# VectorE's route steps placed singly between the scans, residuals and statistics of a linear recurrence

## The chip, the cores and the metric

One core of a Trainium2 chip runs the whole program. The metric is device time in microseconds (us), the median of several runs. The engines are TensorE (PE; PEld is its weight load), VectorE (DVE), ScalarE (ACT), GpSimd (POOL) and SyncE (SP). Each works through its own list of instructions in order and meets the others through semaphores: an instruction waits until a counter has reached a number, and raises one when it is done. In times, L1223 is line 1223 of the kernel.

## The reference

The input is `x` of 8 sequences x 1024 positions x 128 channels in float32. Four residual blocks follow one another, each on a layer norm of x: a DeltaNet attention, a mixture of experts (8 experts, top 2), a linear recurrence, and the same mixture of experts again.

```
x = x + deltanet(layernorm(x))
x = x + moe(layernorm(x))
x = x + recurrence(layernorm(x))
x = x + moe(layernorm(x))

recurrence(y):  r, k, v = split(y @ W_rkv + b);  r = sigmoid(r);  k = exp(k)
                u1[t] = lam * u1[t-1] + k[t] * v[t];   u2[t] = lam * u2[t-1] + k[t]
                ((u1 + gamma * k * v) / (u2 + gamma * k + 1e-6) * r) @ W_o + b_o

moe(y):         logits = y @ router.T;  the two best experts e1, e2 of each token
                weights = their softmax, normalised over the two
                sum over the two of weight * (gelu(y @ w_fc[e] + b_fc[e]) @ w_proj[e] + b_proj[e])
```

## The kernel before

The 8192 tokens lie in SBUF as `x`, 128 partitions by 64 blocks of 128 channels. The change lies in the third part, the recurrence, which also prepares the last mixture of experts: `linrec_vector` on VectorE, `linrec_scalar` on ScalarE, `linrec_tensor` on TensorE, and a loop on GpSimd. All of them run over b = 0 to 8 (GpSimd to 9), in which group b of 8 blocks goes through the recurrence (b < 8), group b - 1 gets its residual and its second layer norm, and group b - 2 is routed. Route groups count on from the first mixture, so that group b has the route number g = 8 + b.

One iteration b of VectorE is, in this order:

- `next_rows(b + 1)`: adds the two halves of the first mixture's results (`rs` or `hidf`, L1178), adds that to x (L1179), and takes mean and variance of the 8 blocks (`variances`: 8 bn_stats L750, 8 bn_aggr L754, shift L756, rstd L757). The last raises `l_var`.
- `residual(b - 1)`: adds the recurrence's output from PSUM to x in two halves (L1189), each behind `l_out`.
- `route_variances(8 + b - 1)`: the same statistics of the new x, ends with `moe_var`.
- `choose(8 + b - 2)`: copies the logits `lg` from PSUM (waits for `moe_lg`), takes the two best (L928, L931), their difference `dlt` (for ScalarE's tanh), a one-hot `oh` and the `hit` table (for TensorE's ranks).
- `denominator(b)`: the scan of u2 (L1199), the carried last column, and u2 + gamma k (L1202), which raises `l_den`.
- `weigh(8 + b - 2)` and `place(8 + b - 2)`: the two weights (from the tanh) go into `ysc`; the ranks become slots, `slot_u` (L971), which raises `moe_slot`.
- `numerator(b)`: k times v from PSUM (L1209), the scan of u1 (L1214), its carry and u1 + gamma kv (L1216).
- `ratio(b)`: waits for `l_inv` (ScalarE's exp(-ln u2)), one Newton step (L1223, L1224), the quotient (L1225) and the product with r (L1229), which raises `l_xT`.

`Chain` is how VectorE orders dependent instructions: `mark` lets an instruction raise the engine's own semaphore and returns its number, `wait` waits for such a number, and `link` does both at once, so that the next instruction waits for this one.

The others in iteration b, in order. ScalarE: the two halves of output b - 1 (L1537), `rows(b + 1)` (waits for `l_rstd`, 8 normalisations L1282), `turned(b + 1)` (two copies L1516), `route_tanh` (L1398), `route_rows(8 + b - 1)` (waits for `moe_rstd`, 8 normalisations L1282 into `ysc`), `inverse(b)` (waits for `l_den`; Ln L1550 and Exp L1553, each with a table load, raises `l_inv`), `route_turned` (L1394) and `gates(b + 1)`. TensorE: `project(b - 1)` (L1897, waits for `l_xT`), `back(b - 1)` (L1904, raises `l_out`), `front(b + 1)` (L1880), `route_ranks(8 + b - 2)` (L1761, L1762), `inputs(b + 1, 0)` (L1889), `route_turn(8 + b - 1)` (L1744), `inputs(b + 1, 1)`, and `route_logits(8 + b - 1)` (L1752), which waits for `moe_slot` of the group before.

GpSimd computes `rstd ** -0.5` and the scaled shift (`power`, L623 and L624), and sends each routed group to the experts' buffer `xs` in 16 indirect DMAs, two for each `send` (L651). Its order:

```python
            for b in range(B + 2):
                if b >= 3:
                    for n in range(4, 6):
                        send(B + b - 3, n)
                if b + 1 < B:
                    linrec_power(b + 1)
                if b >= 3:
                    for n in range(6, BPB):
                        send(B + b - 3, n)
                if 1 <= b <= B:
                    route_power(B + b - 1)
                if 2 <= b <= B:
                    for n in range(4):
                        send(B + b - 2, n)
```

`linrec_power` waits for `l_var` and raises `l_rstd`; `route_power` waits for `moe_var` and raises `moe_rstd`; `send` waits for `moe_slot`. The second mixture of experts starts when SyncE has loaded its first rows from `xs`, for which it waits until all sends of the route groups up to number 13 have landed (group 13 is placed in iteration 7).

## Time and profile before

| | before |
|---|---|
| median of 3 runs | 1388.56 us (1386.71 to 1389.43) |
| the profiled execution | span 1388.4 us, no further time around it |
| VectorE busy | 1099.2 us, 79% |
| TensorE busy | 992.2 us, 71% |
| GpSimd busy | 788.6 us, 57% |
| ScalarE busy | 718.3 us, 52% |

Busy times are means over four parts with different limits. The recurrence lies between about 816 us (the last sends of the first mixture's results) and 1090 us (the first load of the second mixture's rows). The page's chain of work that ended last, over the whole span, is TensorE 29%, VectorE 27%, GpSimd 16%.

### The profile page before, as it was taken

What the parts mean: (1) busy time and instruction counts of PE and PEld (TensorE: products, weight loads), DVE (VectorE), ACT (ScalarE), POOL (GpSimd) and SP (SyncE); (2) the same over time, 40 slices, a digit from 0 to 9 for tenths busy, and PEclk for the clock granted to TensorE, in tenths of its full rate; (3) what the DMA queues carried; (4) which work ended last, traced back from release to release, by engine and by line L of the source; (5) the groups of instructions that cost most, each with busy time, mean ns of one, the idle gap of its engine ahead of it and who ended that gap; (6) DMA issues with size and microseconds to landing.
All of it is one profiled execution on the core that took longest, in us unless ns stands there. A gap on an engine that the chain in (4) does not pass through costs nothing.

```text
span 1388.4 us, 33048 instructions
## 1 busy us (share of the span) xinstructions
PE 992.2 (71%) x11963; PEld 727.7 (52%) x11963; DVE 1099.2 (79%) x3207; ACT 718.3 (52%) x1534; POOL 788.6 (57%) x670
## 2 busy tenths in 40 slices
PE   5547768678786555699999945655554599999960
PEld 2214455445555444588878832333333388878850
DVE  1487899989989885699788845898988689788845
ACT  3444354452534121567777736665664467777740
POOL 3332157666665516567777651267777747777650
PEclk9777769596876656699999976776676699999985
DMA  5101001111111102369788831112111659778839
GB/s 136 47 23 45 29 27 58 38 47 44 64 59 32 56 3 103 124 236 296 266 271 288 277 116 61 60 61 69 37 39 43 216 194 301 252 269 285 282 106 350
DMA packets 78624, 184.32 MB, mean 133 GB/s; under 512 B 16735, under 2 KB 44826, under 8 KB 68224
## 3 DMA queue, kind: packets, MB, share of 16 engines
q1 hardware_dynamic: 51280, 142.04, 30.7%
q0 software_dynamic: 17280, 35.70, 7.3%
q10 hardware_dynamic: 9904, 4.49, 1.2%
q8 instruction: 96, 1.57, 0.5%
q14 instruction: 64, 0.52, 0.1%
HBM read 131.20 MB, written 52.79 MB: 133 GB/s over the span
## 4 chain that ended last, share of the span: by engine, by line
PE 29%; DVE 27%; POOL 16%; issue 13%; ACT 7%; DMA 5%; SPq 1%; POOLq 0%; DVEq 0%; ACTq 0%
POOL xs L651 6%; POOL res L701 6%; PE ps L1605 5%; DMA res<-orow,idt 2%; POOL rn L634 2%; PE ps L1825 2%; PE ps L1827 2%; PE ps L1826 2%; PE ps L1837 2%; PE ps L1839 2%; PE ps L1838 2%; DVE prod L828 2%; DVE t_p L832 1%; PE ps L1643 1%; ACT ysc L1282 1%
## 5 line engine op out<-in xcount | busy, mean ns | idle before, releaser
L701 POOL DMA_INDIRECT res<-orow,idt x284 | 295.6, 1041 | 128.5 <-issue 79.8
L651 POOL DMA_INDIRECT xs<-ysc,slot_u x256 | 282.0, 1102 | 132.5 <-issue 72.8
L1140 DVE TENSOR_TENSOR hidl<-hidf,hidh 128x512 fp32r<-128x512 f32 (+1 forms) x320 | 198.5, 637 | 18.4 <-ACT hidh L1467 12.8
L1465 ACT ACTIVATE hidf<-ps,wb 128x512 f32<-128x512 f32 (+1 forms) x320 | 198.8, 656 | 4.7 <-PE ps L1827 3.9
L1825 PE MATMUL ps<-yTh,wb 128*128 128x512 f32 (+1 forms) x320 | 127.0, 397 | 0.0
L1837 PE MATMUL ps<-hidh,wb 128*128 128x512 f32 (+1 forms) x320 | 124.7, 390 | 0.0
L1826 PE MATMUL ps<-yTl,wb 128*128 128x512 f32 (+1 forms) x320 | 119.6, 374 | 0.0
L1827 PE MATMUL ps<-yTh,wb 128*128 128x512 f32 (+1 forms) x320 | 119.6, 374 | 0.0
L1839 PE MATMUL ps<-hidh,wb 128*128 128x512 f32 (+1 forms) x320 | 117.8, 368 | 0.0
L1838 PE MATMUL ps<-hidl,wb 128*128 128x512 f32 (+1 forms) x320 | 117.4, 367 | 0.0
L1475 ACT ACTIVATE out_t<-ps,wb 128x512 f32<-128x512 f32 (+1 forms) x80 | 51.4, 642 | 116.3 <-PE ps L1839 116.3
L623 POOL TENSOR_TENSOR rstd<-rstd,neg_half 128x8 f32<-128x8 f32 x16 | 27.4, 1710 | 145.9 <-DVE rstd L757 145.9
L634 POOL TENSOR_TENSOR rn<-ss,neg_half 128x64 f32<-128x64 f32 x8 | 86.0, 10746 | 33.7 <-DVE ss L781 33.7
L1467 ACT ACTIVATE hidh<-ps,wb 128x512 fp32r<-128x512 f32 (+1 forms) x160 | 103.3, 645 | 0.0
L641 POOL TENSOR_TENSOR ro<-ro,neg_half 128x16 f32<-128x16 f32 x16 | 49.4, 3085 | 75.1 <-DVE ro L903 75.0
L1889 PE MATMUL ps<-lin,w_rkv 128*128 128x512 f32 x96 | 62.2, 804 | 29.1 <-issue 27.9
L1282 ACT ACTIVATE y<-x,shift,rstd 128x128 f32<-128x128 f32 x128 | 51.0, 483 | 56.1 <-POOL shift L624 56.1
L1605 PE MATMUL ps<-yT,tap 128*128 128x512 f32 x128 | 75.8, 746 | 3.8 <-issue 1.6
L1148 DVE TENSOR_TENSOR orow<-ps,wts 128x512 f32<-128x512 f32 (+1 forms) x80 | 49.9, 624 | 34.8 <-DMA res<-orow,idt 24.9
L1880 PE MATMUL ps<-ident,y 128*128 128x128 f32 x64 | 23.0, 436 | 63.0 <-ACT y L1282 57.3
L1139 DVE CAST hidh<-hidf 128x512 fp32r<-128x512 f32 (+1 forms) x160 | 67.5, 422 | 0.0
L1827 PEld LDWEIGHTS ps<-yTh,wb 128*128 128x128 f32 x320 | 61.4, 192 | 11.5
(265 smaller groups left out, 2550.5 us busy)
## 6 DMA issues: line engine op xcount, KB each, us to landing
wb<-wblob SPq DMA_DIRECT2D x80, 1032.0 KB, 6.3
xt<-xs SPq DMA_DIRECT2D x62, 288.0 KB
wblob<-hl SPq DMA_DIRECT2D x16, 512.0 KB
fin<-res SPq DMA_DIRECT2D x14, 512.0 KB, 10.6
hidf<-res SPq DMA_DIRECT2D x10, 512.0 KB, 4.1
res<-orow,idt POOLq DMA_INDIRECT x284
xs<-ysc,slot_u POOLq DMA_INDIRECT x256, 2.5
rs<-res SPq DMA_DIRECT2D x8, 512.0 KB, 4.5
```

Of the source, the lines that this page charges most:

```text
L634: pool.tensor_tensor(rn[:, :, :], ss[:, :, :], neg_half[:, 0:2 * HEADS * BPB].rearrange("p (n h) -> p n h", n=BPB), ALU.pow).then_inc(s("d ...
L651: pool.indirect_dma_start(xs[:, :], bass.IndirectOffsetOnAxis(slot_u[:, g % 2, k, n:n + 1], 0), ysc[:, g % 2, n, :], None).then_inc(s(f"mo ...
L701: pool.indirect_dma_start(res[m][:, :], bass.IndirectOffsetOnAxis(idt[:, t % IR, j:j + 1], 0), orow[:, t % OR, j, :], None, bounds_check=2 ...
L1140: ve.tensor_tensor(hidl[:, t % 2, c, 0:n], hidf[:, t % 2, c, 0:n], hidh[:, t % 2, c, 0:n].bitcast(F32), ALU.subtract)\
L1465: ins = act.activation(hidf[:, t % 2, c, 0:n], ps[:, c, 0:n], ACT.Gelu_apprx_tanh, bias=b_col)
L1605: ins = pe.matmul(ps[:, BK_A, :].rearrange("p (j t) -> p j t", j=Q), tap[:, k, :], yT[:, g % 2, r, :, k:k + P], start=k == 0, stop=k == 3)
L1825: pe.matmul(ps[:, c, 0:n], high, yTh[:, t % 2, 0:n], start=True, stop=False)
L1826: pe.matmul(ps[:, c, 0:n], high, yTl[:, t % 2, 0:n], start=False, stop=False)
L1827: pe.matmul(ps[:, c, 0:n], low, yTh[:, t % 2, 0:n], start=False, stop=True).then_inc(sm("fc"), 1)
L1837: pe.matmul(ps[:, 5, 0:n], high, hidh[:, t % 2, c, 0:n], start=(c == 0), stop=False)
L1838: pe.matmul(ps[:, 5, 0:n], high, hidl[:, t % 2, c, 0:n], start=False, stop=False)
L1839: ins = pe.matmul(ps[:, 5, 0:n], low, hidh[:, t % 2, c, 0:n], start=False, stop=(c == HC - 1))
```

## The change

VectorE's iteration is written out as one list. Each step of the route (choose, weigh, place) stands singly between larger steps of the recurrence and of the statistics, and a wait names the instruction whose result is needed, with at least one other instruction behind that one, where before `link` made each instruction wait for the one in front of it. On ScalarE `route_tanh` goes ahead of `rows` and `turned`; on TensorE `route_ranks` goes ahead of `front`. The functions whose lines the diff takes out (`residual`, `next_rows`, `denominator`, `numerator`, `ratio`) are among those printed above; "..." stands for them.

```diff
@@ -1182,53 +1182,185 @@
             def linrec_vector():
...
+                def halves_added(b):
+                    at, landed, count = results_at(b)
+                    ve.wait_ge(s(landed), count)
+                    return ch.mark(ve.tensor_tensor(rs[at][:, 0], rs[at][:, 0], rs[at][:, 1], ALU.add))
+                def rows_added(b, added):
+                    at = results_at(b)[0]
+                    xb = x[:, b % B * BPB:(b % B + 1) * BPB, :]
+                    ch.wait(added)
+                    ve.tensor_tensor(xb, xb, rs[at][:, 0], ALU.add).then_inc(s("r_took"), 1)
+                def residual(b, half):
+                    ve.wait_ge(s("l_out"), b * GPB + half + 1)
+                    xg = x[:, bass.ds(b * BPB + half * GB, GB), :]
+                    ve.tensor_tensor(xg, xg, ps[:, 3 + 3 * half, :].rearrange("p (n c) -> p n c", n=GB), ALU.add)\
+                        .then_inc(s("l_x"), 1)
+                def sums(n0, stats):
+                    for j in range(BPB):
+                        ins = ve.bn_stats(stats[:, j, :], x[:, bass.ds(n0 + j, 1), :].rearrange("p a c -> p (a c)"))
+                    return ch.mark(ins)
+                def moments(summed, stats, mv, y_sem, y_at):
+                    ch.wait(summed)
+                    carry_wait()
+                    ve.wait_ge(s(y_sem), y_at)
+                    for j in range(BPB):
+                        ins = ve.bn_aggr(mv[:, j, :], stats[:, j, :])
+                    return ch.mark(ins)
+                def spreads(found, mv, rstd, shift, var_sem):
+                    ch.wait(found)
+                    ve.tensor_scalar(shift[:, :], mv[:, :, 0], -1.0, None, ALU.mult)
+                    ve.tensor_scalar(rstd[:, :], mv[:, :, 1], LN_EPS, None, ALU.add).then_inc(s(var_sem), 1)
+                def iteration(b):
                     p = b % 2
...
+                    more, state, back, route = b + 1 < B, b < B, b >= 1, b >= 2
+                    g, r = B + b - 2, B + b - 1
+                    if route:
+                        ve.wait_ge(s("moe_lg"), g + 1)
+                        k_lg = ch.mark(ve.tensor_copy(lg[:, :, :],
+                                                      ps[:, route_banks(g)[2], 0:BPB * E].rearrange("p (n e) -> p n e", n=BPB)))
+                    if more:
+                        k_rs = halves_added(b + 1)
+                    if route:
+                        ch.wait(k_lg)
+                        for j in range(BPB):
+                            ins = ve.max(top[:, j, :], lg[:, j, :])
+                        k_top = ch.mark(ins)
+                    if back:
+                        residual(b - 1, 0)
+                    if route:
+                        ch.wait(k_top)
+                        for j in range(BPB):
+                            ins = ve.max_index(idx[:, j, :], top[:, j, :], lg[:, j, :])
+                        k_idx = ch.mark(ins)
+                        ve.tensor_tensor(dlt[:, :], top[:, :, 1], top[:, :, 0], ALU.subtract).then_inc(s("moe_dlt"), 1)
+                    if more:
+                        rows_added(b + 1, k_rs)
+                    if route:
+                        ch.wait(k_idx)
+                        k_idxf = ch.mark(ve.tensor_copy(idxf[:, :, :], idx[:, :, 0:2]))
+                    if back:
+                        residual(b - 1, 1)
+                    if route:
+                        ch.wait(k_idxf)
+                        for k in range(2):
+                            ins = ve.tensor_tensor(oh[:, k], bc(iota8[:, :], 1, BPB), bc(idxf[:, :, k], 2, E), ALU.is_equal)
+                        k_oh = ch.mark(ins)
+                    if more:
+                        ve.wait_ge(s("r_took"), b + 2)
+                        k_sum = sums((b + 1) * BPB, stats)
+                    if route:
+                        ch.wait(k_oh)
+                        ve.tensor_tensor(hit[:, :, :], oh[:, 0], oh[:, 1], ALU.add).then_inc(s("moe_hit"), 1)
+                    if back:
+                        ve.wait_ge(s("l_x"), (r - B + 2) * GPB)
+                        k_rsum = sums(r % B * BPB, r_stats)
+                    if more:
+                        k_mv = moments(k_sum, stats, mv, "l_y", (b + 1) * BPB)
+                    if route:
+                        ve.wait_ge(s("moe_tanh"), g + 1)
+                        ve.tensor_scalar(w12[:, 0, :], tnh[:, :], -0.5, 0.5, ALU.mult, ALU.add)
+                        k_w = ch.mark(ve.tensor_scalar(w12[:, 1, :], tnh[:, :], 0.5, 0.5, ALU.mult, ALU.add))
+                    if more:
+                        spreads(k_mv, mv, rstd, shift, "l_var")
+                    if back:
+                        k_rmv = moments(k_rsum, r_stats, r_mv, "moe_y", r * BPB)
+                    if route:
+                        ch.wait(k_w)
+                        for k in range(2):
+                            ins = ve.tensor_tensor(ohw[:, k], oh[:, k], bc(w12[:, k, :], 2, E), ALU.mult)
+                        k_ohw = ch.mark(ins)
+                    if back:
+                        spreads(k_rmv, r_mv, r_rstd, r_shift, "moe_var")
+                    if route:
+                        ch.wait(k_ohw)
+                        ve.wait_ge(s(f"moe_sent{g % 2}"), 16 * 2 * BPB * (g // 2))
+                        ch.mark(ve.tensor_tensor(ysc[:, g % 2, :, D:D + E], ohw[:, 0], ohw[:, 1], ALU.add))
+                        ch.mark(ve.scalar_tensor_tensor(ysc[:, g % 2, :, TO:TO + E], oh[:, 1], float(B * L),
+                                                        bc(ids[:, g % B * BPB:(g % B + 1) * BPB], 2, E), ALU.mult, ALU.add))
+                    if state:
+                        ve.wait_ge(s("l_k"), (b + 1) * GPB)
+                        k_u2 = ch.mark(ve.tensor_tensor_scan(flat(l_u2), flat(l_dec), flat(l_k[p]), 0.0, ALU.mult, ALU.add))
+                    if route:
+                        bank = route_banks(g)[3]
+                        total = ps[:, bank, BPB * E:2 * BPB * E].rearrange("p (n e) -> p e n", n=BPB)
+                        ve.wait_ge(s("moe_rank"), g + 1)
+                        k_tot = ch.mark(ve.tensor_copy(tot[:, :, :], total))
+                    if state:
+                        ch.wait(k_u2)
+                        if b + 1 < B:
+                            k_u2 = ch.mark(ve.tensor_copy(l_k[1 - p][:, :, 0:1], l_u2[:, :, P:P + 1]))
+                    if route:
+                        ch.wait(k_tot)
+                        base = first[:, :] if g % B == 0 else run[:, 1 - g % 2, :, BPB - 1]
+                        k_tot = ch.mark(ve.tensor_tensor(tot[:, :, 0], tot[:, :, 0], base, ALU.add))
+                    if state:
+                        ch.wait(k_u2)
+                        ve.scalar_tensor_tensor(flat(l_u2), flat(l_k[p]), lam[:, 1:2], flat(l_u2), ALU.mult, ALU.add)\
+                            .then_inc(s("l_den"), 1)
+                    if route:
+                        ch.wait(k_tot)
+                        k_run = ch.mark(ve.tensor_tensor_scan(run[:, g % 2].rearrange("p e n -> p (e n)"),
+                                                              restart[:, :, :].rearrange("p e n -> p (e n)"),
+                                                              tot[:, :, :].rearrange("p e n -> p (e n)"), 0.0, ALU.mult, ALU.add))
+                    if state:
+                        numerator_in(b, 0)
+                    if route:
+                        ch.wait(k_run)
+                        k_pos = ch.mark(ve.tensor_tensor(pos[:, :, :], run[:, g % 2], total, ALU.subtract))
+                    if state:
+                        numerator_in(b, 1)
+                    if route:
+                        ch.wait(k_pos)
+                        k_pos = ch.mark(ve.tensor_tensor(pos[:, :, :], pos[:, :, :],
+                                                         ps[:, bank, 0:BPB * E].rearrange("p (n e) -> p e n", n=BPB), ALU.add))
+                    if state:
+                        ve.wait_ge(s("l_kv"), (b + 1) * GPB)
+                        k_u1 = ch.mark(ve.tensor_tensor_scan(flat(l_u1), flat(l_dec), flat(l_kv), 0.0, ALU.mult, ALU.add))
+                    if route:
+                        ch.wait(k_pos)
+                        k_at = ch.mark(ve.tensor_tensor(at[:, :, :, :], oh[:, :, :, :],
+                                                        bc(pos[:, :, :].rearrange("p e n -> p n e"), 1, 2), ALU.mult))
+                    if state:
+                        ch.wait(k_u1)
+                        k_u1 = ch.mark(ve.tensor_copy(carry[:, :], l_u1[:, :, P]))
+                    if route:
+                        ch.wait(k_at)
+                        k_slot = ch.mark(ve.tensor_reduce(slot[:, :, :], at[:, :, :, :], AXX, ALU.add))
+                    if state:
+                        ch.wait(k_u1)
+                        k_u1 = ch.mark(ve.scalar_tensor_tensor(flat(l_u1), flat(l_kv), lam[:, 1:2], flat(l_u1), ALU.mult, ALU.add))
+                    if route:
+                        ch.wait(k_slot)
+                        ve.tensor_copy(slot_u[:, g % 2], slot[:, :, :]).then_inc(s("moe_slot"), 1)
+                    if state:
+                        ve.wait_ge(s("l_den"), b + 1)
+                        ve.wait_ge(s("l_inv"), b + 1)
+                        k_q = ch.mark(ve.scalar_tensor_tensor(flat(l_u2), flat(l_u2), l_const[:, 0:1], flat(l_inv), ALU.add, ALU.mult))
+                        ch.wait(k_u1)
+                        ch.mark(ve.tensor_copy(l_kv[:, :, 0], carry[:, :]))
+                        ch.wait(k_q)
+                        ch.link(ve.scalar_tensor_tensor(flat(l_u2), flat(l_u2), 2.0, flat(l_inv), ALU.subtract, ALU.mult))
+                        ch.link(ve.scalar_tensor_tensor(flat(l_u1), flat(l_u2), -1.0, flat(l_u1), ALU.mult, ALU.mult))
+                        ve.wait_ge(s("l_r"), b + 1)
+                        if b >= 1:
+                            ve.wait_ge(s("l_pj"), b * GPB)
+                        ve.tensor_tensor(l_x.rearrange("p (c q t) -> p c q t", c=CG, t=C),
+                                         l_u1[:, :, 1:1 + P].rearrange("p q (c t) -> p c q t", t=C),
+                                         l_r[p].rearrange("p (q c t) -> p c q t", c=CG, t=C), ALU.mult).then_inc(s("l_xT"), 1)
+                def numerator_in(b, half):
+                    here = slice(Q * half, Q * half + Q)
+                    ve.scalar_tensor_tensor(l_kv[:, here, 1:1 + P],
+                                            ps[:, 4 + 3 * half, :].rearrange("p (q t) -> p q t", t=P),
+                                            b_rkv[:, 2:3], l_k[b % 2][:, here, 1:1 + P], ALU.add, ALU.mult)\
+                        .then_inc(s("l_kv"), 1)
                 ve.wait_ge(s("lam_ready"), 1)
                 ve.memset(l_dec[:, :, 0:1], 0.0)
@@ -1238,21 +1370,7 @@
                 add_results(0)
                 variances(0, BPB, "l_var", "l_y", 0)
                 for b in range(B + 1):
-                    if b + 1 < B:
-                        next_rows(b + 1)
-                    if b >= 1:
-                        residual(b - 1)
-                        route_variances(B + b - 1)
-                    if b >= 2:
-                        choose(B + b - 2)
-                    if b < B:
-                        denominator(b)
-                    if b >= 2:
-                        weigh(B + b - 2)
-                        place(B + b - 2)
-                    if b < B:
-                        numerator(b)
-                        ratio(b)
+                    iteration(b)
                     if b == B - 1:
                         early_table(1)
@@ -1556,11 +1674,11 @@
                     if b >= 1:
                         output(b - 1, 0)
                         output(b - 1, 1)
+                    if b >= 2:
+                        route_tanh(B + b - 2)
                     if b + 1 < B:
                         rows(b + 1)
                         turned(b + 1)
-                    if b >= 2:
-                        route_tanh(B + b - 2)
                     if 1 <= b < B:
                         route_rows(B + b - 1)
                     if b < B:
@@ -1914,10 +2032,10 @@
                     if b >= 1:
                         project(b - 1)
                         back(b - 1)
+                    if b >= 2:
+                        route_ranks(B + b - 2)
                     if b + 1 < B:
                         front(b + 1)
-                    if b >= 2:
-                        route_ranks(B + b - 2)
                     if b + 1 < B:
                         inputs(b + 1, 0)
                     if 1 <= b < B:
```

## Rows read from the trace of the kernel before

**Rows 1.** Waits between 848 and 1080 us: who waited for whom, total us, times, longest.

```profile
DVE seq L1223 <- ACT seq L1553: 11.5, 5, 3.1
...
DVE x L1189 <- PE ps L1904: 5.0, 4, 4.3
```

**Rows 2.** Timeline of VectorE in the recurrence: start, duration, instruction, idle before it.

```profile
873.02 0.16 DVE L757 TENSOR_SCALAR rstd<-mv 128x8 f32<-128x8 f32 x1
...
889.23 1.29 DVE L1223 SCALAR_TENSOR_TENSOR seq<-seq,l_const 128x1032 f32<-128x1032 f32 x1 [3.02 <-ACT seq L1553]
...
912.70 0.17 DVE L971 CAST slot_u<-slot 128x16 uint32<-128x16 f32 x1
...
949.87 1.29 DVE L1223 SCALAR_TENSOR_TENSOR seq<-seq,l_const 128x1032 f32<-128x1032 f32 x1 [2.54 <-ACT seq L1553]
...
954.88 1.22 DVE L1178 TENSOR_TENSOR rs<-rs 128x1024 f32<-128x1024 f32 x1
...
959.83 0.17 DVE L757 TENSOR_SCALAR rstd<-mv 128x8 f32<-128x8 f32 x1
959.90 1.28 DVE L1189 TENSOR_TENSOR x<-x,ps 128x512 f32<-128x512 f32 x2
...
962.90 0.18 DVE L754 BATCH_NORM_AGGREGATE r_mv<-r_stats 128x2 f32<-128x6 f32 x1
...
963.76 0.21 DVE L926 COPY lg<-ps 128x64 f32<-128x64 f32 x1
...
966.66 2.30 DVE L1199 TENSOR_TENSOR_SCAN seq<-seq 128x1032 f32<-128x1032 f32 x1
969.00 0.17 DVE L1201 COPY seq<-seq 128x8 f32<-128x8 f32 x1
...
973.39 0.17 DVE L971 CAST slot_u<-slot 128x16 uint32<-128x16 f32 x1
...
978.97 1.29 DVE L1223 SCALAR_TENSOR_TENSOR seq<-seq,l_const 128x1032 f32<-128x1032 f32 x1
...
1010.66 1.29 DVE L1223 SCALAR_TENSOR_TENSOR seq<-seq,l_const 128x1032 f32<-128x1032 f32 x1 [2.55 <-ACT seq L1553]
...
1062.88 0.17 DVE L971 CAST slot_u<-slot 128x16 uint32<-128x16 f32 x1
```

**Rows 3.** Timeline of GpSimd in the recurrence, same columns.

```profile
943.58 2.77 POOL L651 DMA_INDIRECT xs<-ysc,slot_u  x1 [0.30 <-issue]
...
960.08 1.67 POOL L623 TENSOR_TENSOR rstd<-rstd,neg_half 128x8 f32<-128x8 f32 x1 [0.50 <-DVE rstd L757]
...
966.09 0.96 POOL L651 DMA_INDIRECT xs<-ysc,slot_u  x1 [0.30 <-issue]
967.07 3.36 POOL L623 TENSOR_TENSOR r_rstd<-r_rstd,neg_half 128x8 f32<-128x8 f32 x1
...
1085.05 0.95 POOL L651 DMA_INDIRECT xs<-ysc,slot_u  x1 [0.30 <-issue]
```

**Rows 4.** Timeline of ScalarE, iteration 4.

```profile
962.07 3.19 ACT L1282 ACTIVATE y<-x,shift,rstd 128x128 f32<-128x128 f32 x8 [4.31 <-POOL shift L624]
...
967.24 0.59 ACT L1516 COPY lin<-ps 128x512 f32<-128x512 f32 x1 [1.22 <-PE ps L1880]
...
970.75 3.19 ACT L1282 ACTIVATE ysc<-x,r_shift,r_rstd 128x128 f32<-128x128 f32 x8 [2.81 <-POOL r_shift L624]
```

**Rows 5.** Timeline of TensorE's matmuls in iterations 1 to 3.

```profile
871.78 1.91 PE L1904 MATMUL ps<-ident,l_oT 128*128 128x128 f32 x8
...
890.14 4.44 PE L1889 MATMUL ps<-lin,w_rkv 128*128 128x512 f32 x6
894.42 1.85 PE L1752 MATMUL ps<-routerT,yTf 128*128 128x8 f32 x16
...
898.00 0.65 PE L1904 MATMUL ps<-ident,l_oT 128*128 128x128 f32 x4
...
956.96 0.66 PE L1904 MATMUL ps<-ident,l_oT 128*128 128x128 f32 x4
```

More of the change, by code:

```diff
@@ L1183, in linrec_vector @@
             def linrec_vector():
-                def residual(b):
-                    for half in range(GPB):
-                        ve.wait_ge(s("l_out"), b * GPB + half + 1)
-                        xg = x[:, bass.ds(b * BPB + half * GB, GB), :]
-                        ve.tensor_tensor(xg, xg, ps[:, 3 + 3 * half, :].rearrange("p (n c) -> p n c", n=GB), ALU.add)\
-                            .then_inc(s("l_x"), 1)
-                def next_rows(b):
-                    add_results(b)
-                    variances(b * BPB, BPB, "l_var", "l_y", b * BPB)
```

33 lines of the change are left out of this document (removed).

## The prediction

> **What bounds the kernel now.** I took the page first: its busy shares name no single bound, so I went to the stage that the diff touches, the recurrence (816 to 1090 us), with the waits, then the timelines of VectorE, GpSimd, ScalarE and TensorE in it. Call iteration b the pass of the loop that scans state b, R_b the start of its first ratio instruction (L1223, the one that waits for l_inv), and S_b the moment at which slot_u of that iteration is written (L971).
>
> The waits show VectorE nearly full: 11.5 us of waits for l_inv in five places and 5.0 us for l_out over the whole stretch [rows 1]. But the l_inv waits alternate: R_3 comes at 949.87 after 2.54 us idle, R_4 at 978.97 after none, R_5 at 1010.66 after 2.55 again [rows 2]. Steps of 29.1 and 31.7 us in turn are no sign of an engine that is merely full; they are two loops through GpSimd.
>
> The short loop, R_3 to R_4: the ratio and next_rows(5) end with rstd (the release of l_var) at 959.83 + 0.17 = 960.00, 10.1 us after R_3 [rows 2]. GpSimd was waiting there (0.50 us idle) and runs L623 and L624, four sends, then L623 and L624 for the route, so that ScalarE can begin the route rows at 970.75, 10.7 us on [rows 3, 4]. It normalises them for 3.19 us and, after two table loads, Ln and Exp, releases R_4 5.03 us later [rows 2, 4]. Sum 10.1 + 0.1 + 10.7 + 3.2 + 5.0 = 29.1, the step that is seen: no slack in it.
>
> The long loop: S_2 = 912.87, then 16 sends and two powers on GpSimd and the same ScalarE tail give R_3 37.0 us later (Y); R_3 to S_4 = 973.56 is VectorE's 23.7 us (X) [rows 2]. X + Y = 60.7 us for two iterations. So GpSimd, in order, with sends at 0.96 + 0.30 us each [rows 3], meters the stage; VectorE's l_var and slot_u are what it is fed with.
>
> **The change, part by part.**
>
> *Waits with something behind them.* An instruction that waits for the one before it starts 0.04 us after that one's end (966.66 + 2.30, then 969.00); one that doesn't starts 0.10 us before it (959.90 against 960.00) [rows 2]. For short ones I take 0.11 us a wait. A full iteration has some 27 such waits covered by another instruction (adds 2, two statistics 5, choose 4, weigh 2, place 7, denominator 2, numerator 3, ratio 1, the last copy 1): 27 x 0.11 = 2.9 us of 29.0 VectorE time, so 26.1 without stalls.
>
> The Trainium skill speaks against this: "VectorE: DVE Perf Modes", The DRAIN you can't avoid, says that the pipe empties after every operation and that waits between chained ones cost nothing extra. By it the 2.9 us would be 0. The overlap of 0.10 us in this trace disagrees.
>
> *l_var moves back.* This is the term that counts. In the old order, 5.12 us from the start of next_rows (954.88) to l_var. In the new one residual, route statistics' sums, choose and half of weigh stand ahead of `spreads`. Old order, 959.90 (residual) to 966.66 (scan) is 6.76 us of such work; of it only the route moments (962.90 to 963.76, 0.86) stay behind [rows 2]. So l_var comes 5.12 + 5.90 + 0.15 (the two w12) - 10 x 0.11 = 10.1 us into the iteration, without stalls; 5 us later.
>
> *New stalls in front of it.* VectorE now opens with the copy of lg, which waits for the logits (L1752), and wants residual half 0 after 1.8 us; before, next_rows covered both. L1904's first half needs the projection and ScalarE's l_oT after l_x. At the pace of iteration 3: ready at 956.96 + 0.66 = 957.6, 2.7 us after 954.95, a stall of 1.0. In iteration 1 the second inputs took 4.44 us behind an idle gap; the logits ended at 896.27 and l_out came at 898.65, 2.0 and 4.4 us after the ratio's end at 894.28 [rows 2, 5]: stall 2.7. If the 1.85 us of logits double as well, 4.5. I take 2.7, since TensorE's gap ahead of the second route_turn gets longer than in iteration 1 (it waits for the inverse on ScalarE). l_var: 12.8 us in.
>
> *Collisions on GpSimd.* A send that begins within a VectorE scan took 2.77 us, L623 3.36 instead of 1.67; a send begun 0.57 us ahead of the scan stayed at 0.96 [rows 2, 3]. In the new order scan u2 starts 1.2 us after l_var and u1 6.9 us after it. L623 starts at 0.08, so L624 (1.75 later) falls into u2: +1.7. The fourth send falls into u1: +1.1. So l_var to the end of the route power is 9.0 (10.7 less the 1.7 of that L623) + 2.8 = 11.8; without collisions 9.0. The other way, early sends no longer meet u1, as slot_u comes after it.
>
> *slot_u moves back*, behind numerator, scan u1 and its multiply: 973.56 to 978.97 less the 0.18 copy = 5.2 us later, less 2.9 for waits. *route_tanh and route_ranks* go ahead of rows and front: their results were there in time before, and w12 now comes 5 us after dlt; nothing. The y_sem wait behind the sums: only iteration 0 waits there and ScalarE's gates(0) set it; nothing. If that cover went, the tanh would cost its own 0.2 us on ScalarE.
>
> *Sum.* New short loop: ratio 5.05 + l_var 12.8 + 0.08 + 11.8 + 3.2 + 5.03 = 38.0 us a step. That GpSimd waits for l_var and not the reverse: its twelve sends end 12 x 1.26 + 0.4 = 15.5 us after S_b, l_var comes at least 0.1 + 5.05 + 12.8 = 17.9 after it, more when R_b waits.
> - Iteration 1 (no route): residual waits for l_out at about 872.6, half of L1904's eight [rows 5]; then both residuals and r sums 3.0, the second add 1.15, sums 1.6, moments and spreads 0.9: l_var 879.2 against 873.18, and L624 is held by u2 for 1.2 more. R_1 = 889.23 + 7.2 = 896.4.
> - R_1 to R_2: no sends yet, but ScalarE is serial: 5.05 + 12.8 + 3.75 + rows and turned 5.8 (962.07 to 967.83) + 3.2 + 5.03 = 35.6 [rows 4]. R_2 = 932.0.
> - Four steps of 38.0: R_6 = 1084.0.
> - Iteration 7 has no next rows: R_6 to S_7 = 5.05 + 20.2 = 25.3 (18.4 in place of 20.2 at a stall of 1.0). S_7 = 1109.3, against 1063.05: +46.3.
> - From there 16 sends lead into the second expert stage: before, 1063.05 to 1086.00 = 22.95 [rows 3]; without a scan 16 x 1.26 + 0.3 = 20.5: -2.5.
> Total +43.8 on the span of 1388.4, which is the profiled execution's own time and 0.16 below the median: 1432.
>
> **Bounds.** Stall 1.0 and no collisions: R_1 +6.0, then 32.3, four steps of 33.5, 23.5: S_7 = 1085.0; +19.5, 1408. Stall 4.5: 37.4, four of 39.8, 27.1: S_7 = 1120.1; +54.6, 1443.
>
> **Rivals.**
> 1. *Faster: VectorE's full share decides.* Place: the whole loop. If VectorE's 2.9 us a full iteration go into the end, six of them give -17: 1371. For it: VectorE busy nearly throughout, short waits. It decides only if GpSimd's twelve sends still run when l_var comes, over 17.9 us after S_b; they take 15.5. Against: the 0.50 us in which GpSimd already waits for l_var. 0.07.
> 2. *Only the long loop moves.* If l_var is not late (an order of releases I have misread), slot_u still is: X grows from 23.7 to 5.05 + 21.0 + 2.7 = 28.8, the sends lose one collision (37.0 to 35.2): +3.3 for two iterations; S_7 = R_2 + 3X + 2Y by +11.7, less 2.5: 1397. 0.08.
> 3. *It cancels*: shorter waits pay for the later l_var, 1388. That needs l_var no more than 3 us later; the rows say 5 ahead of stalls. 0.03.
> 4. *The change doesn't shorten VectorE at all*: each instruction still waits for the pipe of the one before. l_var another 1.1 us later in five steps, S_7 2 us more: about 1440. 0.02. This is the rule of the page named above.
>
> **How the numbers follow.** Forecast (the short loop, fed late) 0.80: 1432, its own range 1408 to 1443. Rivals as given. The range 1404 to 1445 takes in the bounds and rival 4, with a little on each side, and leaves out 1, 2 and 3 with 0.18. About 0.2% (2.8 us) can be told from no change here. Faster 0.08 (rival 1 and a touch), same 0.04, slower 0.88.
>
> **What would show it.** VectorE: idle ahead of the first ratio instruction of about 10 us in each of iterations 3 to 6, released by ScalarE's Exp; 1 to 4 us ahead of lg or residual half 0; no gaps of 0.03 between route steps. GpSimd: its idle time ahead of L623 on rstd, released by VectorE, some 10 us an iteration. R_b steps of 33 to 40 us. The prediction is wrong if GpSimd finds l_var ready, or if l_inv is there when VectorE comes to the ratio; then the steps would be 26 to 31 us.

## The result, and the profile after

The changed kernel takes 1430.99 us, the kernel before 1387.63 beside it: 1.0324 times as long, 95% interval 1.0304 to 1.0344. The profiled execution has a span of 1426.2 us, 37.8 more than before, while the medians differ by 43.4. From R_0 (the first ratio instruction of iteration 0, now L1345) to SyncE's first load of `xt`, with which the second expert stage begins, the stage takes 862.64 to 1134.12 = 271.5 us, against 863.07 to 1089.91 = 226.8 before. That is +44.6; behind the stage the profiled execution was 6.4 us shorter than the one before (292.1 us against 298.5). So the stage is the measure used for every kernel below: it leaves out what single executions differ by elsewhere.

Waits of GpSimd for l_var in the kernel before, between 848 and 1080 us (who waited for whom: total us, times, longest), and waits of the changed kernel between 848 and 1125 us. They answer to [rows 1]: L1345 is L1223, L1199 is L1189.

```profile
POOL rstd L623 <- DVE rstd L757: 46.6, 4, 27.1
```

```profile
POOL rstd L623 <- DVE rstd L1218: 103.7, 6, 34.8
DVE seq L1345 <- ACT seq L1671: 57.8, 8, 10.0
DVE lg L1226 <- PE ps L1870: 14.1, 6, 3.2
DVE x L1199 <- PE ps L2022: 7.5, 7, 3.6
```

VectorE waited 11.5 us for l_inv, now 57.8. GpSimd now stands before the power of the next rows in all six iterations of this stretch that have one (before, in four of them), and lg, which never had to be waited for, is waited for six times.

VectorE's timeline of the changed kernel from R_3 to R_4 (start, duration, instruction; in brackets the idle time before it and what ended it); it answers to [rows 2].

```profile
968.78 1.29 DVE L1345 SCALAR_TENSOR_TENSOR seq<-seq,l_const 128x1032 f32<-128x1032 f32 x1 [9.98 <-ACT seq L1671]
...
972.64 1.23 DVE L1354 TENSOR_TENSOR lin<-seq,lin 128x1024 f32<-128x1024 f32 x1
977.08 0.23 DVE L1226 COPY lg<-ps 128x64 f32<-128x64 f32 x1 [3.21 <-PE ps L1870]
...
979.48 0.69 DVE L1199 TENSOR_TENSOR x<-x,ps 128x512 f32<-128x512 f32 x1 [0.49 <-PE ps L2022]
...
987.32 0.16 DVE L1218 TENSOR_SCALAR rstd<-mv 128x8 f32<-128x8 f32 x1
...
988.62 2.30 DVE L1289 TENSOR_TENSOR_SCAN seq<-seq 128x1032 f32<-128x1032 f32 x1
990.84 0.20 DVE L1294 COPY tot<-ps 128x64 f32<-128x64 f32 x1
...
994.18 2.29 DVE L1325 TENSOR_TENSOR_SCAN seq<-seq 128x1032 f32<-128x1032 f32 x1
...
996.99 1.28 DVE L1338 SCALAR_TENSOR_TENSOR seq<-seq,lam 128x1032 f32<-128x1032 f32 x1
998.19 0.17 DVE L1341 CAST slot_u<-slot 128x16 uint32<-128x16 f32 x1
1008.35 1.29 DVE L1345 SCALAR_TENSOR_TENSOR seq<-seq,l_const 128x1032 f32<-128x1032 f32 x1 [9.98 <-ACT seq L1671]
```

Read three things. The change does shorten VectorE: 39.57 us from R_3 to R_4 less the idle 9.98, 3.21 and 0.49 is 25.9, against 29.1 in the iteration without idle time before; the copy at 990.84 begins 0.08 us ahead of the scan's end. l_var comes at 987.48, 18.7 us after R_3, where it came 10.1 after it. And all that VectorE saves, and more, it spends standing.

GpSimd in the same iteration, and the first and last of the sixteen sends of group 13; it answers to [rows 3].

```profile
987.57 1.67 POOL L623 TENSOR_TENSOR rstd<-rstd,neg_half 128x8 f32<-128x8 f32 x1 [11.60 <-DVE rstd L1218]
989.32 1.59 POOL L624 TENSOR_TENSOR shift<-shift,rstd 128x8 f32<-128x8 f32 x1
...
995.03 2.21 POOL L651 DMA_INDIRECT xs<-ysc,slot_u  x1 [0.30 <-issue]
997.27 2.54 POOL L623 TENSOR_TENSOR r_rstd<-r_rstd,neg_half 128x8 f32<-128x8 f32 x1
999.89 0.20 POOL L624 TENSOR_TENSOR r_shift<-r_shift,r_rstd 128x8 f32<-128x8 f32 x1
...
1111.59 1.06 POOL L651 DMA_INDIRECT xs<-ysc,slot_u  x1 [7.75 <-DVE slot_u L1341]
...
1130.98 0.96 POOL L651 DMA_INDIRECT xs<-ysc,slot_u  x1 [0.30 <-issue]
```

GpSimd, which stood 0.50 us for l_var in this iteration before, now idles 11.60 us for it; then it needs 12.5 us to the end of the route power. L624, the fourth send and the route's L623 are all longer than their bare 0.20, 0.96 and 1.67.

ScalarE behind it (compare [rows 4]): the rows begin 0.04 us after GpSimd's end, and the ratio starts 0.11 us after Exp is done; only then come the copies of the turned rows (L1512), which the logits need.

```profile
1000.13 3.19 ACT L1400 ACTIVATE ysc<-x,r_shift,r_rstd 128x128 f32<-128x128 f32 x8 [3.42 <-POOL r_shift L624]
...
1007.09 1.15 ACT L1671 ACTIVATE seq<-seq,l_const 128x1032 f32<-128x1032 f32 x1
1008.15 0.57 ACT L1512 COPY yTf<-ps 128x512 f32<-128x512 f32 x1
```

TensorE ahead of lg, one iteration earlier (compare [rows 5]):

```profile
969.20 1.12 PE L1862 MATMUL ps<-ident,ysc 128*128 128x128 f32 x4 [6.62 <-ACT yTf L1512]
970.11 5.25 PE L2007 MATMUL ps<-lin,w_rkv 128*128 128x512 f32 x6
975.19 1.85 PE L1870 MATMUL ps<-routerT,yTf 128*128 128x8 f32 x16
```

It idles 6.62 us for the copy, computes the second half of the inputs and then the logits, whose end at 977.04 is what releases lg at 977.08.

### The profile page after: what moved, and what is told of

It reads as the page before. It is cut to its first block, busy times and chain, and to the rows that moved or that the text cites. A ratio compares the mean times of both kernels' runs of the same rounds, so it can differ in the third digit from the quotient of the medians.

```text
span 1426.2 us, 33034 instructions
## 1 busy us (share of the span) xinstructions
PE 1003.5 (70%) x11963; PEld 732.9 (51%) x11963; DVE 1084.9 (76%) x3207; ACT 717.3 (50%) x1534; POOL 783.4 (55%) x670
## 3 DMA queue, kind: packets, MB, share of 16 engines
q1 hardware_dynamic: 51280, 142.04, 29.9%
q8 instruction: 97, 1.59, 0.5%
## 4 chain that ended last, share of the span: by engine, by line
PE 33%; DVE 26%; POOL 14%; issue 12%; ACT 9%; DMA 4%; SPq 1%; POOLq 0%; DVEq 0%; ACTq 0%
PE ps L1723 5%; POOL res L701 5%; POOL xs L651 4%; PE ps L2007 2%; DMA res<-orow,idt 2%; PE ps L1943 2%; PE ps L1945 2%; PE ps L1944 2%; ACT ysc L1400 2%; PE ps L1955 2%; PE ps L1957 2%; PE ps L1956 2%; DVE prod L828 2%; DVE t_p L832 2%; POOL rn L634 2%
## 5 line engine op out<-in xcount | busy, mean ns | idle before, releaser
L651 POOL DMA_INDIRECT xs<-ysc,slot_u x256 | 271.1, 1059 | 126.9 <-issue 73.7
L623 POOL TENSOR_TENSOR rstd<-rstd,neg_half 128x8 f32<-128x8 f32 x16 | 27.3, 1709 | 202.6 <-DVE rstd L1218 107.9
L1862 PE MATMUL ps<-ident,ysc 128*128 128x128 f32 x128 | 33.8, 385 | 67.7 <-ACT yTf L1512 60.9
L1723 PE MATMUL ps<-yT,tap 128*128 128x512 f32 x128 | 78.7, 770 | 3.9 <-issue 1.6
```

The lines of the kernel that those rows point to most:

```text
L651: pool.indirect_dma_start(xs[:, :], bass.IndirectOffsetOnAxis(slot_u[:, g % 2, k, n:n + 1], 0), ysc[:, g % 2, n, :], None).then_inc(s(f"mo ...
L1723: ins = pe.matmul(ps[:, BK_A, :].rearrange("p (j t) -> p j t", j=Q), tap[:, k, :], yT[:, g % 2, r, :, k:k + P], start=k == 0, stop=k == 3)
```

## Experiments

Three explanations stand against each other. F: the late l_var costs the time, through GpSimd. S: the late slot_u costs it. W: the new waits on VectorE (for lg and l_out) cost it by themselves. Ratios are to the kernel before on the same chip; "stage" is R_0 to the first load of `xt`, as its difference from 226.8 us.

| kernel | time us | ratio and 95% interval | stage |
|---|---|---|---|
| after | 1430.99 | 1.0324 (1.0304 to 1.0344) | +44.6 |
| x1 after, next rows in a block first | 1395.26 | 1.0053 (1.0036 to 1.0069) | +7.0 |
| x2 before, late l_var | 1432.34 | 1.0328 (1.0297 to 1.0359) | +44.8 |
| x3 before, late slot_u | 1405.97 | 1.0133 (1.0104 to 1.0162) | +19.5 |
| x4 before, tanh and ranks moved | 1386.56 | 1.0000 (0.9983 to 1.0017) | +1.5 |
| x9 = x2 and x4 | 1444.77 | 1.0434 (1.0397 to 1.0471) | +54.4 |
| x10 = x3 and x4 | 1404.76 | 1.0126 (1.0094 to 1.0158) | +17.8 |
| x7 after, two sends behind the power | 1438.98 | 1.0373 (1.0344 to 1.0403) | +51.0 |
| x5 before, the same | 1391.59 | 1.0039 (1.0020 to 1.0058) | +6.4 |
| x12 after, all sends first | 1415.87 | 1.0213 (1.0191 to 1.0235) | +29.6 |
| x11 after, Ln and Exp first | 1417.05 | 1.0212 (1.0178 to 1.0247) | +30.6 |
| x8 fed early | 1384.66 | 0.9991 (0.9977 to 1.0004) | -0.9 |
| x13 = x8, Ln and Exp first | 1376.51 | 0.9926 (0.9903 to 0.9950) | -6.5 |

**x1: the change without its late l_var.** slot_u and the rest stay as changed.

```diff
+                    if more:
+                        rows_added(b + 1, halves_added(b + 1))
+                        ve.wait_ge(s("r_took"), b + 2)
+                        spreads(moments(sums((b + 1) * BPB, stats), stats, mv, "l_y", (b + 1) * BPB), mv, rstd, shift, "l_var")
                     if route:
                         ve.wait_ge(s("moe_lg"), g + 1)
...
-                        k_rs = halves_added(b + 1)
...
-                        spreads(k_mv, mv, rstd, shift, "l_var")
```

> The changed kernel with one part undone: the next rows' two adds, statistics and l_var stand as one block at the head of VectorE's iteration again; everything else stays interleaved, slot_u stays late. Theory F (l_var reaches GpSimd late): the short loop through GpSimd falls back under 30 us, and only the late slot is left: 1390 to 1397 us, waits of VectorE for l_inv under 4 us each, no wait of GpSimd for rstd over 2 us. Theory S (the late slot_u costs it): stays at 1425 to 1435. Theory W (the new waits for lg and l_out on VectorE, some 2.7 us in seven iterations, cost it; this version covers them too): about 1412, with GpSimd still waiting for rstd.

1395.26 us, within F's range: 36 of the 43 us come back from one move. VectorE's rows show what is left:

```profile
948.40 0.17 DVE L1334 CAST slot_u<-slot 128x16 uint32<-128x16 f32 x1
958.55 1.29 DVE L1338 SCALAR_TENSOR_TENSOR seq<-seq,l_const 128x1032 f32<-128x1032 f32 x1 [9.98 <-ACT seq L1664]
968.51 0.16 DVE L1218 TENSOR_SCALAR rstd<-mv 128x8 f32<-128x8 f32 x1
...
987.67 1.29 DVE L1338 SCALAR_TENSOR_TENSOR seq<-seq,l_const 128x1032 f32<-128x1032 f32 x1 [2.61 <-ACT seq L1664]
```

l_var is at R + 10.1 again, and the steps alternate (36.5, 29.1, 34.7, 29.1), the pattern of the long loop. Two details missed: idle times of 8 to 10 us in front of the ratio, and 3.0 us for which GpSimd still stands before the power in every second iteration. That the late slot_u makes the idle times is argued from the alternation, and x8, which writes slot_u early too, has 7.9 us less in the stage. This move also takes the waits for lg and l_out away (0.3 and 1.5 us are left), so x1 by itself does not part F from W.

**x2: the late l_var alone, in the old kernel.** No wait is covered, nothing else moves.

```diff
                     if b + 1 < B:
-                        next_rows(b + 1)
+                        add_results(b + 1)
...
                         choose(B + b - 2)
+                    if b + 1 < B:
+                        variances((b + 1) * BPB, BPB, "l_var", "l_y", (b + 1) * BPB)
```

> The kernel before with one part of the change alone: the next rows' statistics (and so l_var) stand behind residual, route statistics and choose, every link stays, slot_u stays where it was. l_var comes about 11.9 us into the iteration instead of 5.1. F: steps between ratios of 36 to 38 us, 1425 to 1436. S: 1388, since slot_u doesn't move. W: 1388 to 1392, since lg and l_out are awaited no earlier than before by more than 2.5 us.

1432.34: the whole loss. The steps are 37.1, 38.0, 37.4, 37.4, 37.5. Two rows of its waits:

```profile
POOL rstd L623 <- DVE rstd L757: 87.8, 6, 33.8
...
DVE w L943 <- ACT tnh L1400: 30.7, 5, 6.1
```

GpSimd waits for l_var as in the changed kernel. VectorE's wait has another name: in the old order of ScalarE the tanh stands behind the rows that wait for the late power, so `weigh` stops 6.1 us and finds l_inv ready later. The loop is as long, whichever instruction stands in it. VectorE waits for lg nowhere in x2 and slot_u keeps its place, so neither W's waits nor S are needed for a loss of this size. That the stage agrees with the change's to 0.2 us is chance: x9, which adds the change's order of ScalarE and TensorE, comes to +54.4.

**x3: the late slot_u alone.** `place` goes behind the numerator.

```diff
                         weigh(B + b - 2)
-                        place(B + b - 2)
                     if b < B:
                         numerator(b)
+                    if b >= 2:
+                        place(B + b - 2)
+                    if b < B:
                         ratio(b)
```

> The kernel before with another part alone: place (and so slot_u) stands behind the numerator, about 5.2 us later, l_var stays. F: only the loop over two iterations gets longer, by some 3.5 us: 1394 to 1402. S: 1425 to 1435. W: 1388.

1405.97: S is rejected as the cause of 43 us, but 18 us is above F's range.

```profile
POOL rstd L623 <- DVE rstd L757: 46.6, 2, 28.1
POOL xs L651 <- DVE slot_u L971: 46.5, 6, 13.4
```

Here the sends wait for slot_u (46.5 us, 20.1 before), not the power for l_var. The steps 35.6, 30.8, 35.6, 29.4 make 65 to 66 for two iterations; I had 64.

**x4, x9, x10: tanh and ranks.** The change's edit of ScalarE and TensorE alone, then with x2 and with x3.

```diff
+                    if b >= 2:
+                        route_tanh(B + b - 2)
                     if b + 1 < B:
                         rows(b + 1)
                         turned(b + 1)
-                    if b >= 2:
-                        route_tanh(B + b - 2)
...
```

> The kernel before with route_tanh ahead of rows on ScalarE and route_ranks ahead of front on TensorE, nothing else. All theories: no change within 3 us of the kernel before, as both engines wait for GpSimd behind these steps (2.8 us idle ahead of the route rows); if the waits for dlt and hit hold the rows up, up to 8 us slower.

> The kernel before with the late l_var (next rows' statistics behind choose, all links kept, slot_u where it was) and with route_tanh and route_ranks moved as in the change, so that VectorE no longer waits for a tanh that stands behind the late rows. F (l_var late): still steps of 35 to 39 us between ratios, 1420 to 1436, now with VectorE's waits on l_inv instead of on the tanh. If the tanh behind the rows was the cause in the run without it: 1388 to 1396. S (late slot_u): 1388.

> The kernel before with place behind the numerator (slot_u 5.2 us later, l_var where it was) and with route_tanh and route_ranks moved. F: only the loop over two iterations is longer, three times 5.2 us less two collisions of a send with the scan and the end's 2.3: 1394 to 1401, and no waits of VectorE for the tanh. If it stays at 1406: the late slot alone has that price and the tanh none. S: 1425 or more.

Alone they change nothing in the time. In x10 nothing either (1404.76, above F's range like x3), so x3's 18 us are the slot's own. In x9 the tanh waits go, as they should, and the kernel is slower still, 1444.77, above the range: in iterations 4 to 6 l_out is waited for 2.9 to 3.3 us where x2 waited 1.1 to 1.3. In iteration 4 TensorE's second inputs take 4.86 us at a granted clock of 0.55, instead of 2.74 at 1.00 in x2, and the route's L623 takes 2.90 us instead of 1.67, as it begins within scan u1. The steps from R_3 on are 40.4 to 40.8. Here a wait removed inside a loop only let VectorE arrive earlier at the next one.

**x7 and x5: two sends behind the route power**, in the changed and in the old kernel, to shorten the piece of GpSimd between l_var and the rows.

```diff
                 if b >= 3:
-                    for n in range(6, BPB):
-                        send(B + b - 3, n)
+                    send(B + b - 3, 6)
                 if 1 <= b <= B:
                     route_power(B + b - 1)
+                if b >= 3:
+                    send(B + b - 3, 7)
```

> The changed kernel with only GpSimd's list changed: one of the two sends between linrec_power and route_power stands behind route_power. l_var is as late as in the change. F: the way from l_var to the route power gets 2.5 us shorter, so each of four steps some 2 to 3 us: 1417 to 1424. W (stalls of VectorE on lg and l_out): unchanged, 1428 to 1434.

> The kernel before with the same edit of GpSimd's list and nothing else. F: both loops lose the 2.5 us of two DMAs ahead of the route power; the long one falls from 60.7 to 58.2 us for two iterations, VectorE's own 29.0 a step is then the bound: 1380 to 1385. If VectorE's work alone bounds the stage: 1386 to 1389.

Both slower, both expected faster. ScalarE and GpSimd of x7:

```profile
962.87 3.19 ACT L1401 ACTIVATE ysc<-x,r_shift,r_rstd 128x128 f32<-128x128 f32 x8 [3.80 <-DMA xs<-ysc,slot_u]
```

```profile
957.60 1.23 POOL L624 TENSOR_TENSOR r_shift<-r_shift,r_rstd 128x8 f32<-128x8 f32 x1
...
960.36 1.10 POOL L651 DMA_INDIRECT xs<-ysc,slot_u  x1 [0.30 <-issue]
```

The route power is done at 958.83, 9.0 us after l_var instead of 12.6, but ScalarE now waits for a DMA: `ysc` has two buffers, and the rows may only go into one when the sends that read it have landed. They begin 1.4 us after the last send's instruction ended, 13.0 us after l_var, where the changed kernel has 12.65. x5 shows the same 1.4 us, 968.68 to 970.07. GpSimd's order had the sends ahead of that power for a reason which the waits of the old kernel don't show, because the power comes 0.6 us later than the buffer (last send's end 939.60 + 1.4, rows at 941.65).

The larger part of x7's loss lies at the end of the stage. The last two sends of group 13 now stand behind a route power, and that one waits 2.7 us for VectorE's last statistics (2.3 in x5). From S_7 to the first load of `xt` it is 27.6 us in x7 against 22.8 in the changed kernel, and 29.9 in x5 against 26.9 in the kernel before: 4.8 and 3.0 of the 6.4 us that either stage gets longer.

**x12: all sends ahead of both powers**, in GpSimd's idle time.

```diff
-                    for n in range(4, 6):
+                    for n in range(4, BPB):
                         send(B + b - 3, n)
                 if b + 1 < B:
                     linrec_power(b + 1)
-                if b >= 3:
-                    for n in range(6, BPB):
-                        send(B + b - 3, n)
```

> The changed kernel with one edit on GpSimd: all four sends that are left of a group (n = 4 to 7 are eight instructions) go ahead of linrec_power, where GpSimd stands idle for 7 to 13 us in every iteration, and none is left between the two powers. The rows of the routing wait for the last send of the group before last as well as for their power (the run with two sends behind the power showed that), and here that send is done before l_var. Theory F (l_var reaches GpSimd late, and what GpSimd then does stands between it and ScalarE's route rows): from l_var to the end of the route power 12.6 us become some 7, so a step of 38.6 becomes 33, where the long loop (S to R 36.3, R to S 28, 64.3 per two iterations) takes over; five iterations have such sends, 5 x 5.5 = 28 us: 1398 to 1408. Theory S (the late slot_u is what costs): slot_u keeps its place behind the ratio, so nothing: 1425 to 1436. Theory W (the new waits on VectorE): nothing: 1425 to 1436.

1415.87: F's direction, 15 us gained instead of 23 to 33. ScalarE shows the floor:

```profile
988.41 3.19 ACT L1397 ACTIVATE y<-x,shift,rstd 128x128 f32<-128x128 f32 x8 [9.38 <-POOL shift L624]
...
994.07 3.19 ACT L1397 ACTIVATE ysc<-x,r_shift,r_rstd 128x128 f32<-128x128 f32 x8
```

GpSimd is done with the route power at 990.25, but ScalarE still has the next rows and their turning copies to do, and starts the route rows without idle time at 994.07: 9.1 us after l_var instead of 7. Steps of 34.5 to 36.1, as R_1 to R_2 of the changed kernel (34.8), which has no sends; that row could have told it. VectorE waits for lg as long as in the changed kernel (13.9 us in six places against 14.1); under W nothing should have been gained.

**x11: Ln and Exp ahead of the route rows**, on the changed kernel's ScalarE.

```diff
+                    if b < B:
+                        inverse(b)
                     if 1 <= b < B:
                         route_rows(B + b - 1)
-                    if b < B:
-                        inverse(b)
```

> The changed kernel with one edit on ScalarE: Ln and Exp of an iteration go ahead of its route rows. It asks through what the short loop closes. If through the ratio (route rows, Ln and Exp, ratio, statistics), the ratio's 10 us of waiting shrink by about the 4.7 that ScalarE now needs less ahead of it, the step of 38.6 becomes some 34, six of them: 1400 to 1408. If through TensorE (route rows, their transposes, the inputs' second half, the logits, the copy lg at the head of VectorE's next iteration, then l_var), the rows go out 3.5 us later (Ln and Exp end at 964.0 where the rows began at 960.6), lg waits longer, the step becomes some 42 and the time 1445 to 1455, although the ratio starts earlier after its slot_u. Theory S (late slot_u) has no reason for a slower kernel here.

1417.05: neither. ScalarE and VectorE:

```profile
998.16 3.17 ACT L1400 ACTIVATE ysc<-x,r_shift,r_rstd 128x128 f32<-128x128 f32 x8
1001.24 0.56 ACT L1512 COPY yTf<-ps 128x512 f32<-128x512 f32 x1
```

```profile
998.36 1.29 DVE L1345 SCALAR_TENSOR_TENSOR seq<-seq,l_const 128x1032 f32<-128x1032 f32 x1 [3.38 <-ACT seq L1671]
...
1009.70 0.22 DVE L1226 COPY lg<-ps 128x64 f32<-128x64 f32 x1 [6.26 <-PE ps L1870]
```

The ratio's idle time falls from 10 to 3.4, lg's rises from 3.2 to 6.3, so the loop closes through TensorE; but I had forgotten that the turned rows' copies stood behind Ln and Exp too. They now follow the rows at once: rows to lg takes 11.5 us here instead of 16.5, the rows come 1.4 us later after l_var, and the steps fall to 34.5 to 36.0.

**x8: fed early.** Choose, weigh and the statistics stand singly with covered waits as in the change, but l_var and slot_u come first. For that, the last six steps of `place` stand in one block with `link` again, behind both inputs of the numerator.

```diff
+                    if more:
+                        rows_added(b + 1, halves_added(b + 1))
+                        ve.wait_ge(s("r_took"), b + 2)
+                        k_sum = sums((b + 1) * BPB, stats)
                     if route:
                         ve.wait_ge(s("moe_lg"), g + 1)
...
+                        k_mv = moments(k_sum, stats, mv, "l_y", (b + 1) * BPB)
...
+                        spreads(k_mv, mv, rstd, shift, "l_var")
                     if back:
                         residual(b - 1, 0)
...
+                        ve.tensor_copy(slot_u[:, g % 2], slot[:, :, :]).then_inc(s("moe_slot"), 1)
                     if state:
                         ve.wait_ge(s("l_kv"), (b + 1) * GPB)
```

> A version for both sides: the steps stand singly and the waits name an earlier instruction as in the changed kernel, but the next rows' statistics come first with the routing's single steps between them, both inputs of the numerator stand ahead of the denominator's scan, and slot_u is written ahead of the numerator's scan. Theory F: l_var comes 5 us after the last ratio instruction as before the change, so the short loop does not decide; slot_u stands where it stood (one numerator input and a half earlier instructions ahead of it, some 2 us of covered waits less), so the long loop is 37.0 + 22.9 = 59.9 per two iterations against 60.7: 1380 to 1388. Theory W (the waits that the single steps bring, lg and l_out, cost by themselves): 1400 and more.

1384.66, the old time within what can be told. So single steps and covered waits as such cost nothing: what the change lost, it lost by its order. They gain nothing either: the step is 29.9 us from R_3 to R_6, the ratio waiting 3.06, and two steps are 59.95 us where the expectation has 59.9 for the long loop.

```profile
DVE lg L1230 <- PE ps L1852: 2.2, 1, 2.2
DVE x L1199 <- PE ps L2004: 1.5, 1, 1.5
```

These are all of VectorE's waits for lg and l_out here (848 to 1125 us). x8 is free of them, like x1, so it doesn't test W; x2 and x12 do, and they reject W as the cause by itself.

**x13: x8 with x11's edit.**

```diff
+                    if b < B:
+                        inverse(b)
                     if 1 <= b < B:
                         route_rows(B + b - 1)
-                    if b < B:
-                        inverse(b)
```

> The version for both sides with one edit more: Ln and Exp go ahead of the route rows on ScalarE, as in the run before on the changed kernel, which showed that the route's turning copies stand behind Ln and Exp and so carry 5 us into the logits. In the version for both sides the ratio still waits 3.06 us for Exp in the steady iterations, and VectorE without that wait needs some 26.8 us for one; GpSimd's 16 sends and two powers with their collisions need some 28. If the loop through Ln and Exp is what is left (theory F, all inputs fed early), the ratio stops waiting, the copies of the turned rows come some 1.4 us earlier, and a step of 29.9 becomes 28.0 to 28.8: 1370 to 1379. If the late route rows make lg or l_out wait as long as the ratio did, nothing: 1382 to 1388.

1376.51, 0.7% faster than the kernel before and the best here.

```profile
1001.33 0.17 DVE L1318 CAST slot_u<-slot 128x16 uint32<-128x16 f32 x1
1005.17 1.29 DVE L1327 SCALAR_TENSOR_TENSOR seq<-seq,l_const 128x1032 f32<-128x1032 f32 x1
1014.24 0.20 DVE L1230 COPY lg<-ps 128x64 f32<-128x64 f32 x1
```

In this iteration VectorE stands still nowhere between slot_u and the ratio. R_2 to R_6 takes 116.5 us where x8 took 123.4; 29.1 a step is a little above the expected 28.8; lg (1.6 to 2.8 us) and l_out (0.7 to 0.9 us) now stop VectorE in some of these iterations.

## Why the prediction was right, and what in it was off

- *Two loops through GpSimd, and l_var as what feeds the short one.* Shown from two sides: x2 adds only the late l_var and loses as much as the change, x1 takes only that away and gets 36 of 43 us back. x8, with the single steps and both l_var and slot_u early, loses nothing. The signs named ahead came too: 9.98 us idle ahead of the ratio at each of R_3 to R_6, and GpSimd idle ahead of L623.
- *Covered waits, 2.9 us.* Measured 3.2 (29.1 to 25.9). Rival 4 fell with it. The Trainium skill, "VectorE: DVE Perf Modes", The DRAIN you can't avoid, reports eight copies that take 13.88 us with a semaphore after each and with one at the end; the trace here differs: 3.2 us for the prediction's 27 covered waits, some 0.12 us each.
- *l_var 10.1 us into the iteration without stalls*: 987.48 - 973.87 - 3.21 - 0.49 = 9.9. *The stall ahead, 2.7*: 3.7 in this iteration, 2.2 to 3.7 in iterations 1 to 6, 4.6 in iteration 7. From iteration 2 on it sits mostly at lg, where VectorE waits for the logits behind TensorE's second inputs, which in this iteration ran at a granted clock of 0.51 (last section).
- *l_var to the end of the route power, 11.8*: 987.57 to 1000.09 = 12.5. L624 in scan u2 (+1.4) and the fourth send in scan u1 (+1.25) were foreseen; that the route's L623 would then begin 0.28 us into u1's multiply (+0.9) was not. This is the mis-sized term of the sum.
- *The steps*: R_1 +6.5 (7.2 expected), R_1 to R_2 34.8 (35.6), four steps to R_6 of 38.2, 39.6, 38.6 and 38.1 (38.0), R_6 to S_7 26.3 (25.3). S_7 at 1111.31 against 1109.3. The last sends end 20.63 us after it, 22.95 before: -2.3 (-2.5). Step and stall terms that are up to 1.6 us off, in both directions, left S_7 2 us late. From the last send's end to the first load of `xt` it was 2.2 us in place of 3.9, which the sum has no term for. That the median came out only 1 us from the forecast is in part luck.
- *What the sum did not depend on, but the reasoning did*: I closed the loop through the ratio. In the changed kernel the end of the ratio has 3.2 us to spare before lg; the tight path goes from the route rows past Ln and Exp to the copies of the turned rows, TensorE's inputs and logits, and lg, and by 0.49 us more through the projection that TensorE runs behind the logits to l_out. From l_var to l_var it is 12.65 to the rows (960.56), 16.52 to lg (977.08) and 10.40 to l_var (987.48): 39.57, the step. The stall term carried this into the sum, but the wrong path made me misjudge x11.
- *Rival 2, only the long loop moves*: refuted as what happened, and too cheap at 1397. x3 and x10, which are that case, give 1405 to 1406: X came to 29 to 31 us and Y to 35 to 39 where I had 28.8 and 35.2. The early sends met no scan any more, as expected, but later ones and the powers did (in x3 a send of 3.06 us and an L624 of 1.58). *Rival 1*: GpSimd stands idle for l_var in every iteration, so the point from which it decides was never reached. *Rival 3* needed l_var within 3 us of its old place; it came 8.6 us later after the ratio (18.7 against 10.1).

What stays open: how much of the stall at lg and l_out would go if TensorE kept its higher clock there. No run holds the clock up with the order unchanged.

## What to carry to other kernels

Before moving a step back on a busy engine, look which other engine already stands waiting for it: here 0.50 us of idle time on GpSimd was the sign that a delay of l_var would go into the steps, whatever VectorE saved. When two engines feed each other in order, add the loop up by every path that returns to the same instruction, and look among the instructions behind a long one (Ln and Exp) for what something else needs first. Then put the producing steps first and hide the rest behind them; x13 has that order, with Ln and Exp first on ScalarE.

## What the runs showed of the hardware

In the changed kernel a GpSimd instruction that begins inside a VectorE scan or multiply with two inputs from SBUF ends with it or later: L624 with scan u2 (989.32 + 1.59 = 990.91, the scan 990.92), a send 0.77 us after scan u1 (995.03 + 2.21 = 997.24, the scan 996.47), L623 1.54 us after the multiply (999.81, 998.27). For the powers that agrees with the Trainium skill, "SBUF — State Buffer", Who interferes with whom: such a VectorE instruction contends with a GpSimd instruction that reads SBUF. The same page infers that `tensor_tensor` does not hold up the generation of descriptors. The indirect send here took 2.21 us instead of 0.96; but it also takes its slots from SBUF, and no run tells which of the two was held up.

The second inputs of the recurrence ran at either clock. Windows of TensorE in the kernel before and after (stretch, its length, busy us and instructions of PE, PEld, DVE, ACT and POOL, then the granted clock, DMA share, GB/s):

```profile
950.80:953.40 2.60, 2.60 (x10) 1.17 (x8) 2.53 (x3) 1.75 (x3) 2.16 (x2) 1.00 0.21 57
```

```profile
970.20:975.20 5.00, 5.00 (x8) 1.94 (x8) 3.60 (x3) 1.75 (x3) 3.78 (x5) 0.51 0.12 44
```

At 1.00 (2.4 GHz) they took 2.74 us, with 1.50 us of idle time ahead of the transposes before them; at 0.51 (1.2 GHz) 5.25 us, after 6.62 us idle. So 2.5 us of the path to lg in that iteration are the clock's. A short idle time is no guarantee: in x11 they took 5.22 us behind 1.68 us idle. What decides it was not measured.
